# A mixture-of-experts layer on eight cores: half of each expert's up weights staged from fp32 behind the running expert and copied into place by VectorE

## The edit

- Up units 2 and 3 of an expert are no longer cast ahead in HBM. For the first expert they are loaded from fp32 with a cast right into the home half of a new buffer `wupc`. For each later expert they are fetched from fp32 into the staging half of `wupc` while blocks of the expert before it run, one unit at about half and one at about three quarters of that expert's blocks.
- In every block, after units 2 and 3, VectorE copies [128 x 8192] bf16 into the home half. A bit in a register chooses the source: the staging half where the next block has a new expert, else the home half itself.
- Units 0 and 1 and the down weights are still cast ahead; the down weights lie in two buffers of two units each.
- The bias has two buffers, for even and odd blocks, each with all four units (2048 KB). A buffer is fetched unless the block two before had the same expert.
- For room, token buffers go from three to two, hidden buffers from three to two and the output buffer from two to one. The first expert's up weights are loaded before the router's products are done, and the tail's buffers lie elsewhere (16 instead of 12 for the sums).

```diff
-U = 4
+U, NP = 4, 2
...
-    wup_d = nc.dram_tensor("wup", [E * U * 128, UW], F32, kind="ExternalInput")
-    wdn_d = nc.dram_tensor("wdn", [E * U * 128, DW], F32, kind="ExternalInput")
-    b1_d = nc.dram_tensor("b1", [E * 2, 2 * 1024], F32, kind="ExternalInput")
+    wua_d = nc.dram_tensor("wua", [E * NP * 128, UW], F32, kind="ExternalInput")
+    wuc_d = nc.dram_tensor("wuc", [E * NP * 128, UW], F32, kind="ExternalInput")
+    wdn_d = nc.dram_tensor("wdn", [E * NP * 128, 2 * DW], F32, kind="ExternalInput")
+    b1_d = nc.dram_tensor("b1", [E, U * 1024], F32, kind="ExternalInput")
...
-    wub_d = nc.dram_tensor("wub", [E * U * 128, UW], BF16)
-    wdb_d = nc.dram_tensor("wdb", [E * U * 128, DW], BF16)
+    wub_d = nc.dram_tensor("wub", [E * NP * 128, UW], BF16)
+    wdb_d = nc.dram_tensor("wdb", [E * NP * 128, 2 * DW], BF16)
...
+        for b in range(40):
+            op = e.memset(cpow[:, b:b + 1], float(1 << (b % 20)) if b < NB else 0.0)
+        op.then_inc(iota_ok, 1)
...
-            r0 = i * U * 128
-            e.dma_start(out=wub_d[r0:r0 + U * 128, :], in_=wup_d[r0:r0 + U * 128, :],
+            r0 = i * NP * 128
+            e.dma_start(out=wub_d[r0:r0 + NP * 128, :], in_=wua_d[r0:r0 + NP * 128, :],
                         max_dma_last_dim=8192).then_inc(wbf_st[i], 16)
-            e.dma_start(out=wdb_d[r0:r0 + U * 128, :], in_=wdn_d[r0:r0 + U * 128, :],
+            e.dma_start(out=wdb_d[r0:r0 + NP * 128, :], in_=wdn_d[r0:r0 + NP * 128, :],
                         max_dma_last_dim=8192).then_inc(wbf_st[i], 16)
...
+    wupa = [at(f"wupa{u}", [128, UW], BF16, base + u * 2 * UW) for u in range(NP)]
+    o = base + NP * 2 * UW
+    wdn = [at(f"wdn{j}", [128, 2 * DW], BF16, o + j * 4 * DW) for j in range(NP)]
+    dn0 = o
+    o += NP * 4 * DW
+    wupc = at("wupc", [128, 2 * NP * UW], BF16, o)
+    spare = o + NP * 2 * UW
+    o += 2 * NP * 2 * UW
+    b1bc = [at(f"b1bc{i}", [128, U * 1024], F32, o + i * 4096 * U) for i in range(2)]
...
+    ysb = at("ysb", [128, D], F32, o)
...
+            if tt == 0:
+                e.wait_ge(cp_ok, NP * (NB - 1))
+            elif tt == 8:
+                e.wait_ge(l_ok, (NB - 1) * U)
+            elif tt == 12:
+                e.wait_ge(up_mm, (NB - 1) * U + 1)
...
+        def stage(t, j):
+            fetch(wupc[:, (NP + j) * UW:(NP + j + 1) * UW], wuc_d, sti[:, NP * t + j:NP * t + j + 1], w_most, st_in[j])
+
+        for i in range(2):
+            e.wait_ge(x1_st[i], 8 * NT)
+        for j in range(NP):
+            e.dma_start(out=wupc[:, j * UW:(j + 1) * UW], in_=wuc_d[j * 128:(j + 1) * 128, :],
+                        max_dma_last_dim=8192).then_inc(up_in[NP + j], 16)
         e.wait_ge(wbf_st[0], 32)
+        for u in range(NP):
+            e.dma_start(out=wupa[u][:, :], in_=wub_d[u * 128:(u + 1) * 128, :]).then_inc(up_in[u], 16)
         e.wait_ge(g_mm, NT)
-        e.wait_ge(xn_ok, NT)
-        for u in range(U):
-            e.dma_start(out=wdn[u][:, :], in_=wdb_d[u * 128:(u + 1) * 128, :]).then_inc(dn_in[u], 16)
         for i in range(2):
             e.wait_ge(t2_st[i], 8 * NT)
             e.wait_ge(xn_st[i], 8 * NT)
-        for h in range(2):
-            e.dma_start(out=b1bc[:, h * 2048:(h + 1) * 2048],
-                        in_=b1_d[h:h + 1, :].broadcast_to([128, 2048])).then_inc(b1_in[h], 16)
+        for j in range(NP):
+            e.dma_start(out=wdn[j][:, :], in_=wdb_d[j * 128:(j + 1) * 128, :]).then_inc(dn_in[j], 16)
+        e.wait_ge(xn_ok, NT)
+        e.dma_start(out=b1bc[0][:, :], in_=b1_d[0:1, :].broadcast_to([128, U * 1024])).then_inc(b1_in[0], 16)
         e.dma_start(out=b2bc[:, :], in_=b2_d[0:1, :].broadcast_to([128, D])).then_inc(b2_in, 16)
-        for u in range(U):
-            if u == 2:
-                e.wait_ge(lst_mm, 1)
-            e.dma_start(out=wup[u][:, :], in_=wub_d[u * 128:(u + 1) * 128, :]).then_inc(up_in[u], 16)
 
         e.wait_ge(idx_ok, 1)
         tokens(0)
         tokens(1)
+        e.wait_ge(nxt_ok, 1)
+        for j in range(NP):
+            stage(0, j)
         for b in range(NB):
             nb = b + 1
+            if 1 <= nb < E:
+                e.wait_ge(wbf_st[nb], 32)
+            if b + 2 < NB:
+                e.wait_ge(xT_mm, b + 1)
+                tokens(b + 2)
             if nb < NB:
-                if nb < E:
-                    e.wait_ge(wbf_st[nb], 32)
+                if b >= 1:
+                    e.wait_ge(l_ok, b * U)
+                fetch(b1bc[nb % 2][:, :], b1_d, b1i[:, nb:nb + 1], b_most, b1_in[nb % 2])
+                e.wait_ge(up_mm, b * U + 1)
+                fetch(wupa[0][:, :], wub_d, dni[:, NP * nb:NP * nb + 1], w_most, up_in[0])
             if b >= 1:
-                e.wait_ge(dn_mm, (b - 1) * U + 3)
-                fetch(wdn[2][:, :], wdb_d, widx[:, b * U + 2:b * U + 3], w_most, dn_in[2])
-            if b + 2 < NB:
-                if b >= 1:
-                    e.wait_ge(xT_mm, b)
-                tokens(b + 2)
-            if b >= 1:
-                e.wait_ge(dn_mm, (b - 1) * U + 4)
-                fetch(wdn[3][:, :], wdb_d, widx[:, b * U + 3:b * U + 4], w_most, dn_in[3])
+                e.wait_ge(dn_mm, b * U)
+                fetch(wdn[1][:, :], wdb_d, dni[:, NP * b + 1:NP * b + 2], w_most, dn_in[1])
             if nb < NB:
-                e.wait_ge(up_mm, b * U + 1)
-                fetch(wup[0][:, :], wub_d, widx[:, nb * U:nb * U + 1], w_most, up_in[0])
                 e.wait_ge(up_mm, b * U + 2)
-                fetch(wup[1][:, :], wub_d, widx[:, nb * U + 1:nb * U + 2], w_most, up_in[1])
-                e.wait_ge(l_ok, b * U + 2)
-                fetch(b1bc[:, 0:2048], b1_d, b1i[:, 2 * nb:2 * nb + 1], b1_most, b1_in[0])
+                fetch(wupa[1][:, :], wub_d, dni[:, NP * nb + 1:NP * nb + 2], w_most, up_in[1])
             if b >= 1:
                 add_rows(b - 1)
                 e.wait_ge(ye_ok, b)
-                fetch(b2bc[:, :], b2_d, b2i[:, b:b + 1], b2_most, b2_in)
+                fetch(b2bc[:, :], b2_d, b2i[:, b:b + 1], b_most, b2_in)
             if nb < NB:
-                e.wait_ge(up_mm, b * U + 3)
-                fetch(wup[2][:, :], wub_d, widx[:, nb * U + 2:nb * U + 3], w_most, up_in[2])
-                e.wait_ge(dn_mm, b * U + 1)
-                fetch(wdn[0][:, :], wdb_d, widx[:, nb * U:nb * U + 1], w_most, dn_in[0])
-                e.wait_ge(up_mm, b * U + 4)
-                fetch(wup[3][:, :], wub_d, widx[:, nb * U + 3:nb * U + 4], w_most, up_in[3])
                 e.wait_ge(dn_mm, b * U + 2)
-                fetch(wdn[1][:, :], wdb_d, widx[:, nb * U + 1:nb * U + 2], w_most, dn_in[1])
-                e.wait_ge(l_ok, b * U + 4)
-                fetch(b1bc[:, 2048:4096], b1_d, b1i[:, 2 * nb + 1:2 * nb + 2], b1_most, b1_in[1])
+                fetch(wdn[0][:, :], wdb_d, dni[:, NP * nb:NP * nb + 1], w_most, dn_in[0])
+                if nb + 1 < NB:
+                    for j in range(NP):
+                        e.wait_ge(cp_ok, NP * b + j + 1)
+                        stage(nb, j)
...
+        if u < NP:
+            e.wait_ge(up_in[u], 16 * (b + 1))
+        elif b == 0:
+            e.wait_ge(up_in[u], 16)
+        else:
+            e.wait_ge(cp_ok, NP * (b - 1) + u - NP + 1)
+        w = wupa[u] if u < NP else wupc
+        w0 = 0 if u < NP else (u - NP) * UW
...
-        e.wait_ge(dn_in[u], 16 * (b + 1))
+        e.wait_ge(dn_in[u // 2], 16 * (b + 1))
...
+        e.memset(s["sk2"][:, 0:2], 0.0)
+        e.tensor_tensor(s["sk2"][:, 2:NB], s["ebf"][:, 2:NB], s["ebf"][:, 0:NB - 2], OP.is_equal)
+        e.drain()
+        e.scalar_tensor_tensor(b1f[:, :], s["sk2"], float(SKIP), s["ebf"], OP.mult, OP.add)
...
+        cv, cw = [s[n].rearrange("p (b j) -> p b j", j=NP) for n in ("cv", "cw")]
+        for j in range(NP):
+            e.scalar_tensor_tensor(cv[:, :, j], s["nb"], float(2 + j), s["kk"], OP.mult, OP.add)
+        e.drain()
+        e.tensor_scalar(s["cw"], s["cv"], 4.0, None, OP.is_ge)
+        e.tensor_scalar(s["kk"], s["ebf"], float(NP * 128), float(NP * 128 + SKIP), OP.mult, OP.add)
+        e.drain()
+        e.scalar_tensor_tensor(s["cv"], s["cv"], 0.0, s["cw"], OP.is_ge, OP.subtract)
+        e.drain()
+        e.tensor_tensor(cw, s["kk"].unsqueeze(2).broadcast_to([128, NB, NP]),
+                        cpj[:, :].unsqueeze(1).broadcast_to([128, NB, NP]), OP.add)
+        e.drain()
+        e.scalar_tensor_tensor(s["cv"], s["cv"], -float(SKIP), s["cw"], OP.mult, OP.add)
+        e.drain()
+        e.tensor_copy(sti[:, :], s["cv"])
+        e.drain().then_inc(nxt_ok, 1)
+        masks = [nc.values_load(mski[0:1, i:i + 1], engines=[mybir.EngineType.DVE], min_val=0, max_val=(1 << 20) - 1,
...
+            if u == 2 and b + 1 < NB:
+                bits = masks[(b + 1) // 20] >> ((b + 1) % 20) if (b + 1) % 20 else masks[(b + 1) // 20]
+                new = bits & 1
+                away = new * (NP * UW)
+            if u >= 2 and b + 1 < NB:
+                dve_home(e, b + 1, u - NP, away)
```

(146 more changed lines are left out.)

32 lines of the change are left out of this document (13 added, 19 removed).

## The program it belongs to

```python
def body(acc, ew):                       # one expert, summed over all 8
    w1, b1, w2, b2, we = ew              # w1: 1024 x 4096, w2: 2048 x 1024
    h = _swiglu(t @ w1 + b1)             # clipped SwiGLU on even/odd columns
    y = h @ w2 + b2
    return (acc + we[:, None] * y, None) # we is 0 for experts not chosen
...
x = x + _layernorm(_L0_attn_ref(_layernorm(x)), axis=-1)
x = x + _layernorm(_L0_ffn_ref(_layernorm(x)), axis=-1)
```

## Where the time went without the edit

| | |
|---|---|
| median of 3 runs (lowest to highest) | 2364.57 us (2295.15 to 2375.81) |
| the profiled execution's own time / its span | 2300.86 us / 2299.3 us |
| busy share of the span: TensorE / VectorE / ScalarE / GpSimd | 70% / 44% / 31% / 26% |
| moved by GpSimd's DMA queue (share of 16 engines' span) | 261.57 MB (65.1%) |
| casts up / down while attention runs | 8 of 8192 KB / 8 of 4096 KB |
| up matmuls of the experts | x2496, 585.7 us busy, 389 ns mean |
| chain that ended last: bias rows / expert up weights by DMA | 6% / 2% of the span |

### One profiled run, no edit

How to read it: one execution, slowest core, us unless ns; L and a number is a source line. 1 busy time by engine, 2 the same in 40 slices (tenths; PEclk the granted TensorE clock), 3 DMA queues, 4 the chain that set the end, 5 groups by cost and what they waited for, 6 DMA issues and landing times.

```text
span 2299.3 us, 27724 instructions; the slowest of 8 cores (2255.4 to 2299.3 us)
## 1 busy us (share of the span) xinstructions
PE 1606.8 (70%) x8168; PEld 746.0 (32%) x8168; DVE 1022.9 (44%) x1624; ACT 718.7 (31%) x1295; POOL 590.9 (26%) x558
## 2 busy tenths in 40 slices
PE   0777787788788730023729898799789887998940
PEld 0232233233233210023714343344334443443420
DVE  6355566566555320221244434344344432444448
ACT  0144455555555610012403222223123221322323
POOL 2000000000000000000015464365445544564536
PEclk9899999999999865555559999899999999999975
DMA  9999999999999999999681755822742548245285
GB/s 165 121 131 109 128 142 134 116 138 140 115 120 133 132 128 149 162 147 146 171 277 19 283 137 203 274 47 33 210 111 37 186 144 285 32 132 199 29 244 223
DMA packets 124766, 335.35 MB, mean 146 GB/s; under 512 B 55568, under 2 KB 61712, under 8 KB 114384
## 3 DMA queue, kind: packets, MB, share of 16 engines
q0 software_dynamic: 102624, 261.57, 65.1%
q1 hardware_dynamic: 22000, 72.01, 10.2%
HBM read 863.80 MB, written 150.47 MB: 441 GB/s over the span
## 4 chain that ended last, share of the span: by engine, by line
PE 42%; DMA 19%; DVE 14%; issue 8%; another core or an unknown queue 6%; DVEq 6%; ACT 3%; POOL 1%; ACTq 1%; SPq 0%; POOLq 0%
PE psU L890 14%; PE psY L911 8%; DMA b1bc<-b,b1i 6%; DVE mxv L373 5%; DMA t<-t2r 4%; PE psP L505 4%; PE psS L553 3%; DMA wup<-wub,widx 2%; PE psT L575 2%; DMA x<-xre 2%; PE psO L594 2%; PE psS L554 2%; PE psS L556 2%; PE psP L534 2%
## 5 line engine op out<-in xcount | busy, mean ns | idle before, releaser
L890 PE MATMUL psU<-wup,xfm 128*128 128x512 bf16 x2496 | 585.7, 389 | 44.4 <-DMA wup<-wub,widx 42.2
L1164 DVE TENSOR_TENSOR gt<-psU,b1bc 128x512 f32<-128x512 f32 x156 | 107.5, 689 | 577.7 <-PE psU L890 239.2
L911 PE MATMUL psY<-wdn,hf 128*128 128x512 bf16 x1248 | 307.2, 391 | 62.6 <-ACT hf L954 39.1
L890 PEld LDWEIGHTS psU<-wup,xfm 128*128 128x128 bf16 x2496 | 242.1, 100 | 323.8 <-issue 78.7
L468 ACT ACTIVATE attnT<-psT 128x512 bf16<-128x512 f32 x448 | 221.9, 507 | 295.2 <-PE psT L578 132.5
L373 DVE TENSOR_REDUCE mxv<-psS 128x1 f32<-128x768 f32 (+7 forms) x256 | 228.2, 891 | 191.4 <-PE psS L556 190.1
L948 ACT ACTIVATE gt<-gt 128x512 f32<-128x512 f32 x156 | 98.2, 630 | 597.0 <-DVE gt L1164 494.7
L505 PE MATMUL psP<-t1fm,wqk 128*128 128x512 bf16 x512 | 181.7, 395 | 26.6 <-DVE kaug L367 22.4
L911 PEld LDWEIGHTS psY<-wdn,hf 128*128 128x128 bf16 x1248 | 121.3, 100 | 227.1 <-issue 96.2
L744 POOL DMA_INDIRECT wdn<-wdb,widx x152 | 153.1, 1007 | 160.5 <-PE psY L911 119.6
L762 POOL DMA_DIRECT2D wdn<-wdb x4 | 2.1, 540 | 706.5 <-PE psV L865 706.5
(11 more groups left out here) (206 smaller groups left out, 1957.0 us busy)
## 6 DMA issues: line engine op xcount, KB each, us to landing
wub<-wup POOLq DMA_DIRECT2D x8, 8192.0 KB, 547.9
wdb<-wdn POOLq DMA_DIRECT2D x8, 4096.0 KB, 584.2
xln<-x SPq DMA_DIRECT2D x16, 512.0 KB, 15.0
xre<-x SPq DMA_DIRECT2D x16, 512.0 KB, 15.8
x<-xre SPq DMA_DIRECT2D x16, 512.0 KB, 14.6
xres<-x SPq DMA_DIRECT2D x4, 2048.0 KB, 70.8
zt<-xnr SPq DMA_DIRECT2D x16, 512.0 KB, 9.0
wup<-wub POOLq DMA_DIRECT2D x4, 2048.0 KB
```

The lines of the kernel that those rows point to most:

```text
L890: mm = e.matmul(psU[n % 2][:, g * 512:(g + 1) * 512], xfm[b % 2][:, kc * B:(kc + 1) * B], wup[u][:, kc * 1024 + g * 512:kc * 1024 + (g + 1 ...
L911: mm = e.matmul(psY[:, t * 512:(t + 1) * 512], hf[m % 3][:, c * B:(c + 1) * B], wdn[u][:, c * D + t * 512:c * D + (t + 1) * 512], start=(u ...
L1164: e.tensor_tensor(g[:, :], ps[:, 0:512], b1bc[:, u * 1024:u * 1024 + 512], OP.add).then_inc(g_ok, 1)
```

## Measured

Change in run time: -8.6%.

The changed kernel takes 2106.13 us (median; 2101.72 to 2191.67), the kernel before 2338.24 us over all its runs beside it. Some executions of both were disturbed and took up to 5% longer; the ratio of the others is 0.914, 95% interval 0.911 to 0.917. The profiled execution took 2110.9 us with a span of 2108.9 us on core 4, the slowest. The forecast was 2085 us, 1970 to 2220.

A forecast was written before the change was run, and what follows sets the result against it. Attention was taken as mostly bound by TensorE and VectorE, loop blocks as TensorE's 21.4 us at full pace. 10 + 55 + 80 + 20 + 100 - 25 = 240 us off 2300 gave 2060, stated as 2085 us, range 1970 to 2220.

The forecast's parts named there:

- The sum ahead of the loop: Before the expert loop: 10 us in attention, 55 at the token reload, 80 in the router's tiles, 20 at the weights.
- The attention term: Attention stage: mostly bound by TensorE and VectorE, so little was expected from it, perhaps 10 us saved.
- The reload: Token reload after attention: shares the DMA engines only with the first expert's weights once casts end earlier; about 55 us saved.
- The tiles' term: Router stage: 16 tiles held by stores in full DMA engines would run at 3.3 us each; about 80 us saved.
- The wait behind the tiles: From 1180 to 1200 us, behind the router's tiles: only weights arrive, and earlier loads save about 20 us.
- the loop's term: Expert loop: 100 us of stalls saved, less 25 us lost to copies, register work and the single output buffer.
- The copies: VectorE in the loop: 76 copies of 8192 elements, at most 3.7 us each, mostly hidden; 25 us lost with other costs.
- its rival: VectorE's copies in the loop: each goes at the two-source pace, 9.5 us; slower kernel given 0.08.
- The stalls saved: Changes of expert in the loop: about 10 MB left instead of 14.5, bias first; 100 us saved, allowing for short experts' staging.
- The strongest way to a slower kernel: Loop: copies of 9.5 us put VectorE 10 us beyond TensorE per block, 400 us in all, about 2450 us; slower: 0.08.
- an allowance: Whole kernel: disturbed executions lift the median, so 2085 us was forecast instead of the summed 2060.

## Review

### Why the time fell by a twelfth, and where the forecast was off

**The main cause is the DMA queue that is empty when attention ends.** The change takes a third of the weight casts out of the attention stage. With that traffic put back, into a buffer that nobody reads, and all else of the change kept, the kernel took 2276.8 us instead of 2106.1, a ratio to the kernel before of 0.990 instead of 0.914: some nine tenths of the gain are the casts. The forecast said that the casts would end near 750 us, and on core 4 the DMA engines' share falls from 1.02 to 0.31 between 720 and 760 us.

**The sum ahead of the loop held, in part by luck: the errors of its parts cancelled.** The forecast was 165 us: 10 in attention, 55 at the token reload, 80 in the router's tiles, 20 at the wait for weights. The first up product came 161 us earlier (mean of the cores, 1204.1 to 1042.8 us), and 175 us later again with the casts put back. By the same means the parts are 42, 47, 57 and 16 us.

- The attention term was mis-sized. TensorE ends attention no earlier than it did (829.5 us before, 831.2 us after, means of the cores), but the last loads and stores of attention do not wait behind casts any more, so that the reload of the tokens begins at 847 instead of 889 us. From the chains that ended last, start and length in us, first the kernel before on core 3, then the changed kernel on core 4; the last line of each is the gather of the first block's tokens:

```profile
873.88 13.98 DMA x<-xre
887.93 32.91 DMA xres<-x
...
1179.43 18.04 DMA xtm<-t,gidx
```

```profile
845.35 2.60 DMA x<-xre
848.46 34.00 DMA xres<-x
...
1038.68 3.65 DMA xtm<-t,gidx
```

- The reload was nearly as forecast. VectorE's idle time before the reloaded tokens fell from 110.7 to 54.9 us, but 14 us of the 110.7 lie ahead of the reload, while the last store landed; from the start of the reload to the router's first product it is 47 us less.
- The tiles' term rested on a miscount. The forecast took a tile for 16 TensorE instructions, 3.3 us at 98 in 20 us; it is 24, 8 products with the identity and 16 for the gate, which makes 4.9 us for each tile and 78 for the sixteen. From the first of them to the last it took 137 us before and 80 after. There TensorE runs at 0.50 of its clock before and after, and in the steady stretch all 20 us are busy, so this is its own pace.
- The wait behind the tiles was put down to weights. What ended it was the gather of the first tokens, issued behind the weight loads in GpSimd's queue: 18.04 us before, 3.65 after.

**The step that failed is the loop's term.** The forecast was 100 us of stalls saved less 25 for the copies, 75 in all; the loop lost 29 (980.8 to 951.5 us). What was mis-sized is the price of the staged units, which the 100 was meant to allow for.

- The copies were sized well. Cut from 8192 to 64 columns, they gave back 16 us of the loop, for 161 us of VectorE's work; the forecast had 25, with register work and the single output buffer, which stayed in that run. One takes 2298 ns, where the forecast's bound was 3.7 us and its rival, at the pace of a two-source operation, 9.5 us. The Trainium skill, "VectorE: DVE Perf Modes", section "The perf-mode tier table", has a bf16 copy within SBUF at four elements a cycle; its clock of 0.96 GHz makes an estimate of 2133 ns for 8192 elements and a fixed part. The trace agrees with the copy's rate, with 2298 ns, and a source chosen by a register did not slow it.
- The stalls saved were the error: 45 us (29 and the copies' 16) instead of 100. The bias wait of 164.0 us on VectorE is gone, but TensorE's gaps over 1 us sum to 73.7 us, and to 76.7 before. They changed their place: 25 to 35 gaps for each core, of up to 6.4 us, became 11 to 15, and 58 of the 74 us now stand before the first up unit of a new expert, up to 27 us at once.
- The new gap is the price of staging. With no staged unit fetched at all (every expert then used the first one's units 2 and 3) the loop took 887.5 us, 64 less, and that wait fell from 88.8 to 18.1 us on core 4. If the three add up, 29, 16 and 64 make 109: the stalls apart from staging were sized well, and the staging was not. A staged fp32 unit holds the DMA engines long for its bytes: on core 4 they were at 1.01 for 154 GB/s from 1172 to 1184 us, while one moved and little else (the stretch of 20 us around it has 0.63 and 91), and at 1.01 for 346 at a change of expert. Fetched from a bf16 copy instead, with the casts present in both kernels, the same units cost 33 us less of loop (949.6 to 916.3).
- The forecast blamed the right experts: those that stage a unit just before their change. In the changed kernel the 29 changes behind an expert of one to four blocks had a gap of 8 to 27 us each, the 27 behind a longer one at most 4.2. But moving the unit does not remove its price. Staged a quarter of the expert earlier, the gaps at changes fell from 58 to 25 us (15 with nothing staged), those before the first up unit of other blocks rose from 6 to 24, the loop fell by only 13 us (951.5 to 938.1) and the time by less than its interval. In every block TensorE waits for the fetch of the first up unit, also where it moves nothing, and that fetch stands in line behind the staged unit: in one block on core 4 it landed 12.5 us after its issue, 1.1 us after the unit.
- What shortened the loop: gaps of all lengths fell by 10 us (88.9 to 78.9). TensorE also worked 62.2 us at the clock's lower level before and 32.2 us after, as a mean; 30 us at half the pace are 15 us lost. Before, the low stretches lie in and just behind the changes, where TensorE worked between many short gaps (0.81 to 0.93 in 20 us stretches with 12 to 20 us busy, on core 3); after, one long gap takes most of the low stretch while TensorE stands (0.50 with 5 us busy, on core 4). These 15 us are worked out, and no run takes them apart. How the rest of 29 splits is open.

**The range and the side.** The strongest way to a slower kernel, copies at 9.5 us each, did not come about. Its 400 us were also too many: two such copies and the 7.94 of 20 us that VectorE was busy make 27.5 us for each block, 6 beyond TensorE's 21.4 and some 240 in all. The sum of the terms was 2060 us, and 2085 with an allowance that had another reason and covered half of the loop's error by luck. The sum took 46 us too much off the loop and 4 too much ahead of it, and the tail came out 6 us shorter than before (87.0 from 93.2 as means of the cores, mostly on two of them; on the slowest core 92.1 from 93.1): 2104, near the measured 2106.

**Open.** Half of the staging's price remains with bf16, and no run took apart whether that is the DMA engines' time, the line in GpSimd's queue or GpSimd's order of issue. Behind a short expert a change's loads can also be issued late: at one change on core 4 the first up unit was asked for 6.7 us after its buffer came free, as GpSimd was at work on earlier fetches. This was seen in the trace alone.

### What to carry to other kernels

Traffic that runs "for free" under a busy stage is paid where that stage ends: look at the DMA share in the stretch behind it, and count the stores and reloads that stand in line there. Price a staged load that casts by the share of the DMA engines that it holds, and not by the bytes that it leaves, and look at what stands behind it in its queue: a fetch that moves nothing waits there too. When a wait is taken away at a stall with several inputs, sum the gaps of the engine that sets the pace before and after; the name of the last input changes more easily than the sum.

### What the chip showed that was not expected

- Removing a wait of 164.0 us on VectorE left TensorE's gaps within 3 us of what they were (76.7 and 73.7 us).
- A copy on VectorE of 8192 bf16 with its source address in a register took 2298 ns on average, and 2293 to 2493 ns over all 76 on core 4, two for each change of expert from the staging half and the others in place.
- Nearly the same idle time cost less here as a few long gaps than as many short ones, by an estimate of 15 us from these figures: time at 1.2 GHz was 73 us before and 74 after, but TensorE was working in 62 us of it before and in 32 after.
- A fetch with its index out of bounds, issued 3.9 us behind a staged unit in the same queue, landed 12.5 us after its issue, 1.1 us after the unit; with nothing staged half of such fetches landed within 2.5 us.
